# Feature-major tensors stored tile by tile, and an alternating order of the down projection's tiles, in a fused attention and FFN kernel

**Profile.** The page is one execution under the profiler, slowest core; times in us unless marked ns, Lnnn a source line. Parts: engine busy times, 40 slices in busy tenths (PEclk is TensorE's granted clock), DMA queues, the critical chain, the costliest instruction groups (busy, mean ns, idle before and its releaser), DMA issues.

```text
span 3402.0 us, 53171 instructions; the slowest of 8 cores (3368.8 to 3402.0 us)
## 1 busy us (share of the span) xinstructions
PE 3194.4 (94%) x17024; PEld 1535.9 (45%) x17024; DVE 2274.4 (67%) x3355; ACT 931.2 (27%) x1654; POOL 594.7 (17%) x499
## 2 busy tenths in 40 slices
PE   3789979999979999999999998999999999999995
PEld 1345545555534444444444443444444444444442
DVE  4578757666536765676666676888657666766675
ACT  2467757576601111110110110122111101101111
POOL 0222203122100000003002103523100120021034
PEclk9899989999989999999999999999999999999998
DMA  9899999987892236228325626688452282265277
GB/s 234 139 161 152 175 153 119 141 121 109 121 181 87 87 125 187 88 90 248 128 90 170 202 87 173 208 263 253 169 175 89 100 262 104 88 197 175 87 235 210
DMA packets 298331, 525.94 MB, mean 155 GB/s; under 512 B 83920, under 2 KB 231504, under 8 KB 255440
## 3 DMA queue, kind: packets, MB, share of 16 engines
q0 software_dynamic: 177552, 285.26, 36.5%
q1 hardware_dynamic: 120512, 237.27, 27.2%
HBM read 386.21 MB, written 100.66 MB: 143 GB/s over the span
## 4 chain that ended last, share of the span: by engine, by line
PE 82%; DMA 5%; SPq 4%; DVE 3%; issue 3%; ACT 2%; POOL 0%; DVEq 0%; POOLq 0%; ACTq 0%
PE bk L484 65%; PE pj L398 12%; DMA acc<-acc_scr 2%; PE pv L450 2%; PE ptp L434 2%; SPq L1214 2%; SPq L1167 1%; DMA x<-x 1%; PE scw L418 1%; DMA qa<-x 1%; DMA s_scr<-srow 1%; ACT p L1006 0%; DVE sc L671 0%; ACT xn L973 0%; DVE x L636 0%
## 5 line engine op out<-in xcount | busy, mean ns | idle before, releaser
L484 PE MATMUL bk<-xb,wqd 128*128 128x512 bf16 x3072 | 704.5, 379 | 0.0
L1067 ACT ACTIVATE dh<-bk 128x512 f32<-128x512 f32 x192 | 114.5, 596 | 1382.3 <-PE bk L484 1382.2
L484 PE MATMUL bk<-xb,wp 128*128 128x512 bf16 x2048 | 483.6, 379 | 0.0
L484 PE MATMUL bk<-xb,wr 128*128 128x512 bf16 x2048 | 464.4, 379 | 0.9 <-DVE dh L801 0.9
L484 PEld LDWEIGHTS bk<-xb,wqd 128*128 128x128 bf16 x3072 | 300.6, 98 | 362.5
L484 PE MATMUL bk<-fb,wqd 128*128 128x512 bf16 x1536 | 360.8, 384 | 43.9 <-DVE acc L796 43.9
L398 PE MATMUL pj<-xn2T,wring 128*128 128x512 bf16 x1344 | 316.6, 380 | 2.1 <-DVE t L648 2.1
L484 PEld LDWEIGHTS bk<-xb,wr 128*128 128x128 bf16 x2048 | 200.3, 98 | 242.8 <-issue 1.4
L484 PEld LDWEIGHTS bk<-xb,wp 128*128 128x128 bf16 x2048 | 200.4, 98 | 241.6
L1380 POOL DMA_DIRECT2D wr<-wgu x128 | 68.7, 537 | 1293.1 <-PE bk L484 1278.9
L671 DVE TENSOR_REDUCE sc<-scw 128x1 f32<-128x640 f32 x256 | 209.2, 817 | 106.8 <-PE scw L426 96.2
(11 more groups left out here) (96 smaller groups left out, 3667.8 us busy)
## 6 DMA issues: line engine op xcount, KB each, us to landing
wr<-wgu POOLq DMA_DIRECT2D x128, 1024.0 KB, 5.1
wr<-wd POOLq DMA_DIRECT2D x64, 1024.0 KB, 5.1
acc_scr<-acc SPq DMA_DIRECT2D x56, 1024.0 KB, 5.2
acc<-acc_scr SPq DMA_DIRECT2D x56, 1024.0 KB, 9.7
wring<-wq POOLq DMA_DIRECT2D x32, 1024.0 KB, 15.6
wring<-wo POOLq DMA_DIRECT2D x32, 1024.0 KB, 12.6
x<-x SPq DMA_DIRECT2D x16, 1024.0 KB, 11.3
s_scr<-srow SPq DMA_DIRECT2D x64, 256.0 KB, 7.4
```

Of the source, the lines that this page charges most:

```text
L484: ins = pe.matmul(ps[:], left[:, k, :], right(u, blk, k), start=(start and k == 0), stop=(k == 7), skip_group_check=True)
L1067: s.activation(dh[u % 3][:, 0, :], x_bank(u)[:], AF.Copy, bias=0.0, scale=1.0).then_inc(x1_done, 1)
```

**Old kernel.**

| | before |
|---|---|
| lowest time of 2 runs | 3405.84 us |
| profiled execution, its own time | 3403.65 us |
| its span (core 5, the slowest) | 3402.0 us |
| spans of the 8 cores | 3368.8 to 3402.0 us |
| PE busy | 3194.4 us (94%) |
| DVE busy | 2274.4 us (67%) |
| ACT busy | 931.2 us (27%) |
| POOL busy | 594.7 us (17%) |
| DMA packets, volume | 298331, 525.94 MB |
| partial sums: loads and stores | 56 and 56, 1 MB each |
| chain that ended last: PE L484 | 65% of the span |
| chain that ended last: loads of partial sums | 2% of the span |

**Reference program.**

```python
xn = _layernorm(x)                                 # x: 16384 x 2048
s = attention(xn)      # RMS norm, wq/wk/wv, rotary, sliding window of 512, softmax, wo
g = silu(ffn(xn))      # int8 weights, 2048 -> 8192 -> 2048
return x + s * g

def ffn(x):
    gate = silu((x @ w_gate) * s_gate)
    up = (x @ w_up) * s_up
    return ((gate * up) @ w_down) * s_down
```

**Patch.** The DRAM copies of s, x and y (`s_scr`, `xt`, `y`) get the shape [16, 128, 2048]: for each half and each tile of 256 features one block, in which a partition's two rows of 1024 tokens stand side by side in one run of 8 KB. Before, they were two runs of 4 KB in a [2048, 2048] tensor. The host arranges x so and arranges y back. In odd chunks the D units take the tiles in the order 4 to 7, 0 to 3. So the last four tiles of a chunk are the first four of the next, in the same buffers, and are neither stored nor loaded in between; the others are, as before. In the last chunks all eight are stored. The load of a partial sum is issued ahead of the loads of s and x, and no longer behind them.

```diff
+def down_order(c):
+    return [0, 1, 2, 3, 4, 5, 6, 7] if c % 2 == 0 else [4, 5, 6, 7, 0, 1, 2, 3]
...
-            seq += [("D", p, c, h) for h in range(8)]
+            seq += [("D", p, c, h) for h in down_order(c)]
...
+def turn(dn):
+    return dn % 8
+
+
+def stored(dn):
+    kind, p, c, h = DOWNS[dn]
+    return turn(dn) < 4 or c == 3
+
+
+def loaded(dn):
+    kind, p, c, h = DOWNS[dn]
+    return c > 0 and turn(dn) >= 4
...
         def acc_ready(u):
             kind, p, c, j = UNITS[u]
             dn, t = acc_of(u)
+            if loaded(dn):
+                v.wait_ge(acc_landed[dn % 4], 16 * tile_loads(dn))
+                return
             if c:
-                v.wait_ge(acc_landed[dn % 4], 16 * (nth_later(u) // 4 + 1))
+                before = down_unit(dn - 4)
+                if c == 1:
+                    v.wait_ge(firstcopy_done, 2 * nth_first(before) + 2)
                 return
...
-            sp.dma_start(out=s_dram[128 * j:128 * (j + 1), 512 * b:512 * (b + 1)],
+            at = 1024 * (j % 2) + 512 * (b % 2)
+            sp.dma_start(out=s_dram[8 * (b // 2) + j // 2][:, at:at + 512],
                          in_=srow[w % 3][:]).then_inc(s_stored[w % 3], 16)
...
         def hid_rows(t, p, h):
-            return t[256 * h:256 * (h + 1), 1024 * p:1024 * (p + 1)].rearrange(
-                "(i r) t -> r i t", r=128)
+            return t[8 * p + h]
 
         def tile_rows(t):
-            return t[:, :, :].rearrange("p (i t) n -> p i (t n)", i=2)
+            return t[:, :, :].rearrange("p q t -> p (q t)")
...
-            sp.dma_start(out=xb_tile(n % 3).rearrange("p (i t) -> p i t", i=2),
-                         in_=hid_rows(s_dram, 1, n)).then_inc(srl_landed[n % 3], 16)
+            sp.dma_start(out=xb_tile(n % 3), in_=hid_rows(s_dram, 1, down_order(3)[n])).then_inc(srl_landed[n % 3], 16)
...
             store_tile(u)
-            if ends(u) and h + 3 < 8:
-                load_s(h + 3)
-                load_x_rows(h + 3)
             if dn + 3 < len(downs):
                 load_acc(downs[dn + 3])
+            if ends(u) and turn(dn) + 3 < 8:
+                load_s(turn(dn) + 3)
+                load_x_rows(turn(dn) + 3)
...
         def add_d(u):
             dn = nth(u, "D")
-            gp.wait_ge(acc_landed[dn % 4], 16 * (nth_later(u) // 4 + 1))
+            if loaded(dn):
+                gp.wait_ge(acc_landed[dn % 4], 16 * tile_loads(dn))
+            else:
+                gp.wait_ge(c11_done, down_unit(dn - 4) + 1)
+                gp.wait_ge(c22_done, down_unit(dn - 4) + 1)
```

More of the change, by code:

```diff
@@ L139, in nth_later, with tile_loads, down_unit @@
     return sum(1 for x in UNITS[:u] if x[0] == "D" and x[2] > 0)
-def tile_stores(dn):
-    return dn // 4 + (4 if dn >= 32 and dn % 4 in (0, 3) else 0)
+DOWNS = [unit for unit in UNITS if unit[0] == "D"]
+def turn(dn):
[6 more added lines that the diff above has]
+    return c > 0 and turn(dn) >= 4
+def tile_stores(dn):
+    own = sum(1 for e in range(dn % 4, dn, 4) if stored(e))
+    return own + (4 if dn >= 32 and dn % 4 in (0, 3) else 0)
+def tile_loads(dn):
+    return sum(1 for e in range(dn % 4, dn + 1, 4) if loaded(e))
+def down_unit(dn):
+    return PLACE[DOWNS[dn]]
 def ends(u):
@@ L155, in own_slot @@
     kind, p, c, j = UNITS[u]
-    return kind == "D" and c == 3 and j == 0
+    return kind == "D" and c == 3 and j == down_order(3)[0]
 def f_slot(p, c, j):
@@ L180, in build @@
     sd_in = dt("sd", [128, 16], F32, kind="ExternalInput").ap()
-    xt_in = dt("xt", [D, TOK], F32, kind="ExternalInput").ap()
+    xt_in = dt("xt", [16, 128, D], F32, kind="ExternalInput").ap()
     lnw_in = dt("lnw", [128, D], F32, kind="ExternalInput").ap()
@@ L189, in build @@
     xn_dram = dt("xn_scr", [TOK, D], BF16, kind="Internal").ap()
-    s_dram = dt("s_scr", [D, TOK], F32, kind="Internal").ap()
+    s_dram = dt("s_scr", [16, 128, D], F32, kind="Internal").ap()
     acc_dram = dt("acc_scr", [8, 128, D], F32, kind="Internal").ap()
-    y_out = dt("y", [D, TOK], F32, kind="ExternalOutput").ap()
+    y_out = dt("y", [16, 128, D], F32, kind="ExternalOutput").ap()
     octx = ExitStack()
@@ L1091, in consume @@
                 if n >= 9:
-                    s.wait_ge(m6_done, PLACE["D", (n - 9) // 32, (n - 9) % 32 // 8, 7] + 1)
+                    last = (n - 9) % 32 // 8
+                    s.wait_ge(m6_done, PLACE["D", (n - 9) // 32, last, down_order(last)[7]] + 1)
                 if n == 5:
@@ L1216, in hid_rows @@
         def hid_rows(t, p, h):
-            return t[256 * h:256 * (h + 1), 1024 * p:1024 * (p + 1)].rearrange(
-                "(i r) t -> r i t", r=128)
+            return t[8 * p + h]
         def tile_rows(t):
-            return t[:, :, :].rearrange("p (i t) n -> p i (t n)", i=2)
+            return t[:, :, :].rearrange("p q t -> p (q t)")
         def load_acc(u):
             kind, p, c, h = UNITS[u]
-            if c == 0:
+            dn = nth(u, "D")
+            if not loaded(dn):
                 return
-            dn = nth(u, "D")
             sp.wait_ge(tile_stored[dn % 4], 16 * tile_stores(dn))
@@ L1233, in load_early_c @@
             i = 3 * (n % 2)
-            sp.wait_ge(tile_stored[i], 16 * (8 + n // 2))
+            sp.wait_ge(tile_stored[i], 16 * (5 + n // 2))
             sp.dma_start(out=acc[i][:], in_=acc_dram[n].rearrange("p (q t) -> p q t", t=512)
@@ L1262, in load_x_rows @@
                 sp.wait_ge(y_done, 2 * (8 + n - 3) + 2)
-            sp.dma_start(out=xb_tile(3 + n % 3).rearrange("p (i t) -> p i t", i=2),
-                         in_=hid_rows(xt_in, 1, n)).then_inc(xrl_landed[n % 3], 16)
+            sp.dma_start(out=xb_tile(3 + n % 3), in_=hid_rows(xt_in, 1, down_order(3)[n])).then_inc(xrl_landed[n % 3], 16)
         def store_tile(u):
@@ L1270, in store_tile @@
             if ends(u):
-                sp.wait_ge(y_done, 2 * (8 + h) + 2)
+                sp.wait_ge(y_done, 2 * (8 + turn(dn)) + 2)
                 sp.dma_start(out=hid_rows(y_out, 1, h), in_=tile_rows(t)
                              ).then_inc(tile_stored[dn % 4], 16)
+                return
+            if not stored(dn):
                 return
@@ L1302, in sync @@
             kind, p, c, h = UNITS[u]
-            if (p, c, h) == (0, 3, 0):
+            if (p, c) == (0, 3) and turn(dn) == 0:
                 sp.wait_ge(m6_done, u)
@@ L1308, in sync @@
                 load_xb(1, 5, 0, 1, 0)
-            if (p, c, h) == (1, 0, 0):
+            if (p, c) == (1, 0) and turn(dn) == 0:
                 for i in range(4):
-                    sp.wait_ge(tile_stored[i], 16 * 8)
+                    sp.wait_ge(tile_stored[i], 16 * 5)
                 for i in range(3):
@@ L1323, in sync @@
                         load_early_x(n + 1)
-            if (p, c, h) == (1, 3, 0):
+            if (p, c) == (1, 3) and turn(dn) == 0:
                 sp.wait_ge(m6_done, u)
@@ L1329, in sync @@
             store_tile(u)
-            if ends(u) and h + 3 < 8:
-                load_s(h + 3)
-                load_x_rows(h + 3)
             if dn + 3 < len(downs):
                 load_acc(downs[dn + 3])
+            if ends(u) and turn(dn) + 3 < 8:
+                load_s(turn(dn) + 3)
+                load_x_rows(turn(dn) + 3)
         for i in range(4):
-            sp.wait_ge(tile_stored[i], 16 * tile_stores(64 + i))
+            sp.wait_ge(tile_stored[i], 16 * (tile_stores(60 + i) + 1))
     def gpsimd(gp):
@@ L1445, in gpsimd @@
                 add_h(u - 1)
-            if u < NU and UNITS[u][:3] == ("D", 0, 3) and 1 <= UNITS[u][3] <= 5:
-                right_x(UNITS[u][3])
+            if u < NU and UNITS[u][:3] == ("D", 0, 3) and 1 <= turn(nth(u, "D")) <= 5:
+                right_x(turn(nth(u, "D")))
     block.tensor(tensor)
@@ L1455, in build, with feature_tiles, tokens_by_rows @@
     return nc
+def feature_tiles(x):
+    t = x.T.reshape(8, 2, 128, 2, 1024).transpose(3, 0, 2, 1, 4)
+    return np.ascontiguousarray(t).reshape(16, 128, 2048)
+def tokens_by_rows(y):
+    t = y.reshape(2, 8, 128, 2, 1024).transpose(1, 3, 2, 0, 4)
+    return t.reshape(D, TOK).T
 def _stage(inputs):
@@ L1529, in _stage @@
             wgu=wgu_st, wd=wd_st, sg=sg_st, su=su_st, sd=sd_st,
-            xt=np.ascontiguousarray(x[TOK * c:TOK * (c + 1), :].T), lnw=lnw_st,
+            xt=feature_tiles(x[TOK * c:TOK * (c + 1), :]), lnw=lnw_st,
             ropec=np.ascontiguousarray(C), ropes=np.ascontiguousarray(Sx),
@@ L1542 @@
     res = run_bass_kernel_spmd(nc, in_maps, core_ids=list(range(NCORES)))
-    y = np.concatenate([np.asarray(r["y"], np.float32).T for r in res.results], axis=0)
+    y = np.concatenate([tokens_by_rows(np.asarray(r["y"], np.float32)) for r in res.results],
+                       axis=0)
     return y.reshape(1, SEQ, D)
```

**Effect.** New time over old: 0.9907, so faster.

| | before | changed |
|---|---|---|
| ratio of the times, 95% interval | | 0.9907 (0.9881 to 0.9933) |
| undisturbed times of the runs | 3395.29 to 3420.21 us | 3371.02 to 3387.05 us |
| span of the profiled execution, slowest core | 3402.0 us | 3375.9 us |
| mean span of its eight cores | 3383.7 us | 3360.5 us |
| DMA volume | 525.94 MB | 475.59 MB |

The kernel is faster by about 0.9%, some 32 us, which is within 2%. Runs in which the cores of a die had a lower granted clock, over 3500 us for either kernel, are in neither column.

A forecast was written before the change was run, and what follows sets the result against it. The prediction took TensorE to bound the kernel where the change acts, with waits in each half's last chunk. It took 14 + 20 = 34 us, with 1 or 2 us for the clock, off 3405 us: 3370 us, range 3350 to 3395 us.

The forecast's parts named there:

- the saved traffic of the earlier chunks: From 2175 to 3150 us: TensorE is busy throughout, so 1 MB partial sums staying in SBUF free transfers nobody awaited; no gain.
- the volume of the last stretch: Last stretch: one of five partial-sum loads goes, one of about 37 MB, so the volume hardly falls.
- the order of issue and the longer runs: Last stretch: partial sums ahead of s and x, and longer runs, help; 36 MB take 109 us rather than 126 us.
- The size: Last stretch: 15 to 25 of 29.8 us of TensorE's waits won, 20 in the middle.
- The assumed rate of 329 GB/s: Last stretch: 36 MB at the 329 GB/s of busy time seen from 2175 to 3150 us take 109 us.
- The step that failed: Last chunk of the first half: loads stand behind four transposing loads; four tiles need none now, so nearly all 14.1 us goes.
- The term for TensorE's clock: TensorE's clock falls after its pauses; fewer pauses give 1 or 2 us more.
- The rival: Last stretch: s and x, pushed back, delay gating, stores and next loads; time does not fall or reaches 3415 us; no chance stated.

**Why the prediction was right or wrong.**

The main cause: in the last 143 us of the kernel the DMA engines are full with s, x, y, weights and partial sums, and TensorE waited for the partial sums. The change moves those bytes faster, through 8 KB runs in place of 4 KB (342 against 290 GB/s for a core in the mean, with the DMA engines 99% and 96% taken), and issues the awaited ones first. TensorE's waits there fell from 23.4 to 5.8 us and the stretch from 143.2 to 119.6 us, mean of eight cores. With only the 4 KB runs put back it was 133.6 us, with only s and x put ahead again 127.7 us. Put into the old kernel alone, the longer runs gave 128.3 us, the order of issue 129.0 us. The alternation of tiles, which removes 50 MB of transfers, gave nothing there alone (143.8 us).

Point by point:

- That the saved traffic of the earlier chunks brings nothing was right for the stretch it named: TensorE is busy for all of 975 us at 171 GB/s before and at 147 after. With the alternation alone undone the mean span of the cores over several executions was 3373.9 us against 3361.9, of which the last stretch explains 2.1 us; the cause of the rest is open.
- That the volume of the last stretch hardly falls, and that the order of issue and the longer runs would bring the gain, was right; both parts were shown alone. The size, 15 to 25 of the slowest core's 29.8 us of waits with 20 in the middle, held at its upper end: 23.9 us on that core (17.6 of 23.4 in the mean of eight). The assumed rate of 329 GB/s was low, the mean was 342.
- The step that failed: the 14.1 us of waits in the last chunk of the first half were put down to partial-sum loads that stand behind four transposing loads, so that nearly all would go. They stayed, 14.1 us on that core and 12.1 against 12.4 us in the mean. The cause is POOL's ten sums and differences for the second half's activations. With them cut to 8 of 2048 columns each, all waits there were gone, with all loads left in place. The trace before the change already had the same rows: POOL's pair of sums, 8.07 us long, DVE's wait of 10.07 us for the add that POOL does behind them, and DVE's sum of weights, 7.85 us long. The prediction took the loads for the cause without a look at these. By the Trainium skill, SBUF — State Buffer, section "SBUF: two separate sides", DVE and GpSimd share a port pair, and of a DVE instruction with two inputs in SBUF and a GpSimd one that reads SBUF the first to start has it for its whole length while "the other fully blocks"; the trace agrees, with a DVE sum of 0.68 us that lasts 7.85 us beside two sums on POOL, 8.05 us together.
- The term for TensorE's clock, 1 to 2 us, was too small. The last stretch shrank by 23.6 us and its waits by 17.6, so 6.0 us came back beyond the waits: TensorE was busy for 104.7 us with the same matmuls before and 98.7 us after. On the slowest core the granted clock from 3300 to 3350 us was 0.85, with 18 us of pauses, before the change, and 1.00 from 3303 to 3353 us after it; eight matmuls took 3.57 us right behind a pause of 8.01 us and 1.89 us later. With POOL's sums cut short, 12.1 us fewer of waits gave 15.6 us.
- The time came out near the forecast, about 3374 us (0.9907 of 3405.84) against 3370, and that is in part luck. Of the sum, 14 us for the first half and 20 us for the last stretch, the first came to nothing. On the slowest core of the profiled executions the last stretch made up some 8 us of it, 3.9 by waits (23.9 against 20) and about 4 by the clock: it fell from 149.1 to 119.7 us.
- The rival was that s and x, pushed back behind the partial sums at an unchanged rate, hold back the stores and so only move the wait. With the whole change except for the longer runs, the rate did stay (289 against 290 GB/s) and s and x did land later (20.8 against 15.8 us after their issue, medians meaned over the cores), yet the waits fell from 23.4 to 16.3 us. So the delay is there and costs less than the order gives. A wait that only moves came from the alternation by itself: 26.0 us of waits instead of 23.4, the longest 16.19 us.

Open: why the partial sums first with 4 KB runs took 133.6 us with the alternation and 129.0 us without. The cores moved 289 and 319 GB/s in these two executions, and single cores differ by 12 to 16 us within each, so it may be the execution rather than the tile order. Open too is what the alternation is worth outside the last stretch. Also open is whether it is the length of a run or the block's lying together in DRAM that counts; the change does both at once.

**What to carry to other kernels.**

When a stretch is full of transfers, ask for each load how many bytes of others stand ahead of it and at what rate they go, before asking how many can be saved. In the last stretch 50 MB less in the whole kernel gave nothing by itself, and the same megabytes in longer runs and another order gave 21.5 us. Saved transfers pay only where they fall: of the 50 MB one lay in the last stretch, among 36, and it was not felt. And where a wait names an add on one engine, read the program of every engine that feeds it around that moment, as a long elementwise operation put beside the matmuls can hold two engines at once.

**What the runs showed of the hardware.**

- With the DMA engines 95 to 101% taken and 35 to 36 MB in the last stretch, a core moved 281 to 319 GB/s in the kernels with 4 KB runs of s, x and y and 333 to 350 GB/s in those with 8 KB runs (means of eight cores, in 50 us of that stretch). In each of the four pairs of kernels that differ by this alone the longer runs were faster, by 31 to 58 GB/s; run length and place in DRAM are not told apart. By the Trainium skill, DMA: Bandwidth & Descriptors, section "Bandwidth", a core gets about 358 GB/s when both cores of an HBM domain stream; the 8 KB kernels come to within 2 to 7% of it in the mean, and single cores of theirs read up to 365 GB/s over 50 us, while the 4 KB ones stay 11% or more below.
- Beside a pair of bf16 sums on POOL (8.05 us) a bf16 sum on DVE that takes 0.68 us alone lasted 7.85 us. In the unit after it the two sums of weights took 3.86 and 5.08 us where 0.69 and 1.22 us is their length alone.
- After a wait of 8.01 us eight matmuls of 128x512 took 3.57 us instead of 1.89, and over the last stretch TensorE was busy for 6.0 us more with the same work when it had 17.6 us more of waits.
- At 8 KB runs and with full DMA engines, 2 MB of s and x issued ahead of a 1 MB partial sum put its landing off from 11.9 to 14.8 us.
